# Graph attention on eight cores: who makes the low halves of the probabilities

## The chip, the cores and the metric

The program runs on the eight cores of one Trainium2 chip. Every core runs the same instructions on its own data, without talking to the others; the host lays the inputs out and joins the results. The metric is the device time of the slowest core in microseconds (us), the median of several executions. Each core has TensorE (matmuls, whose results go to PSUM), VectorE, ScalarE, GpSimd, which does not touch PSUM, and SyncE, which here only issues DMAs. They run side by side and wait for each other through semaphores.

## The reference

Four layers follow each other on x, 4096 nodes of 128 features. The change touches the third, attention over a graph with two heads:

```
q = (x @ Wq).reshape(N, HEADS, DH)          # N = 4096, HEADS = 2, DH = 64
k = (x @ Wk).reshape(N, HEADS, DH)
v = (x @ Wv).reshape(N, HEADS, DV)
scores = jnp.einsum('nhd,mhd->hnm', q * SCALE, k)
scores = jnp.where(adj[None, :, :] > 0, scores, NEG_INF)
attn = jax.nn.softmax(scores, axis=-1)
sat = jnp.einsum('hnm,mhd->nhd', attn, v).reshape(N, V_DIM)
out = jnp.concatenate([sat[:SIZE_U] @ weightr, sat[SIZE_U:] @ weightd], axis=0) + bias
return leaky_relu(out, 0.01)
```

x is normalised before the layer and the result added to x after it. Before it come another graph attention and a mixture of experts, behind it causal attention with gates and a feed-forward layer.

## The kernel before, in words

`stage_graph_attention` (line 932) computes the layer. The queries are cut into 8 chunks (NC) of 512 columns (CW), and each chunk into 64 units (U): two heads by 32 blocks of 128 keys. Unit u of chunk c has the running number n = 64c + u. For each unit

- TensorE makes the transposed scores in one of two PSUM slots of `ga_pt`: two matmuls of queries and keys as sums of two 16-bit parts (lines 1346 and 1348) and four that add the mask (line 1351);
- ScalarE takes the exponential into `ga_probs`, 32-bit, four slots (PSL; line 1255), and rounds it to 16 bits into `ga_probs_hi`, seven slots (HSL; line 1259). This is the unit's *high*;
- the *low*, what the rounding lost, is the difference of the two, in 16 bits, in `ga_probs_lo`, seven slots. GpSimd makes it (line 1097) or VectorE (line 1176). GpSimd has all units of chunk 0 and of the later chunks those whose n is not a multiple of three; VectorE has the rest (`POOL_EVERY`, `on_pool`, lines 947 and 1065). Two semaphores count them, and `low_done(c, u)` (line 1070) names the one and the count that tell of a unit's low;
- TensorE adds high times values to `ga_poA` (line 1361), three units behind the scores, and, again later and for several units in a row, the unit's *tail*: four matmuls with the low or a column of ones into `ga_poB` (lines 1374, 1376, 1377). A tail waits for its low and then counts the unit as used. A group of tails stands at each turn to the maxima, with every unit at least 3.3 places back (TAIL).

A softmax needs the maximum of each row first. For the next chunk, TensorE makes the plain scores for 128 queries and 1024 keys at a time into one of two PSUM slots of `ga_pm` (lines 1303 and 1304), and VectorE adds the mask and reduces them in one operation (line 1116). This is a *maximum*, 32 per chunk (16 for each head); those of chunk 0's second head fall within chunk 0, which has 48. VectorE also converts the adjacency matrix from integers to masks, 16 times per chunk (line 609; the data come by DMA into two slots), turns the maxima into a row of the score matmul (lines 1121 to 1135) and, at the head of the next chunk, makes the outputs of the last (lines 1145 to 1161 and 96).

The order of all this is one list. `schedule()` gives each item a place in units of time: scores of u at t0 + u, low at t0 + u + 1.3, values at t0 + u + 3.4, maxima and conversions at even steps, outputs behind each head. The list is sorted once, and TensorE, VectorE and ScalarE each take from it the items that concern them, in its order. A slot of `ga_pt` is free when its exponential is done, one of `ga_pm` when its reduction is done, one of `ga_probs` when its low is done, and one of the other two when the unit is used. GpSimd has no list: it takes its units by number, each when high and exponential are there.

Of the kernel before, what the change touches and what calls it, by code (L numbers as in the profile page):

```python
# [13 lines left out]
ALU = mybir.AluOpType  # L14
# [13 lines left out]
NC = N // CW  # L28
# [903 lines left out]
def stage_graph_attention(k, gm, a):  # L932
# [6 lines left out]
    PSL = 4  # L939
    HSL = 7  # L940
    LAG = 3
    TAIL = 3.3
    U = H * NT
    KB = DH + 2
    ROW = 96
    BR = ROW + 1
    POOL_EVERY = 3
    PP = 4
    FILLED = 8
    with ExitStack() as ctx:  # L950
# [55 lines left out]
        with ExitStack() as ps_ctx:  # L1006
# [6 lines left out]
            def schedule():  # L1013

                at = [(-100 + n, "item", 0, n) for n in range(ITEMS + 1)] + [(-98.8 + n, "low_item", 0, n) for n in range(ITEMS + 1)]
                for m in range(QN):
                    q = m % CT * 4 + m // CT
                    for h, start in ((0, -96.5 + 2.0 * m), (1, 1.0 + 1.8 * m)):
                        at += [(start, "score_max", 0, ((h,), q)), (start + 0.8, "max", 0, (h, q))]
                at += [(-64.0, "row", 0, 0), (29.6, "row", 0, 1)]  # L1020
                step = (U - 6.0) / (H * QN)
                APART = 1.1
                for c in range(NC):
                    t0 = c * U
                    for u in range(U):
                        at += [(t0 + u, "scores", c, u), (t0 + u + 1.3, "low", c, u), (t0 + u + LAG + 0.4, "values", c, u)]
                    ends = [t0 + (h + 1) * NT - 1 + LAG + 0.45 for h in range(H)]
                    if c == NC - 1:
                        turns = [t0 + 4.0 * i + 0.1 for i in range(2, U // 4)]
                    else:  # L1030
                        turns = [t0 + 0.51 + H * q * step for q in range(QN + 2)]
                    first = 0
                    for turn in sorted(turns + ends):
                        behind = [u for u in range(first, U) if t0 + u + TAIL <= turn or (turn in ends and u < (ends.index(turn) + 1) * NT)]
                        if turn not in ends:
                            behind = [u for u in behind if u < NT or turn > ends[0]]
                        if behind:
                            at += [(turn, "tails", c, (first, behind[-1] + 1))]
                            first = behind[-1] + 1
                    for h in range(H):  # L1040
                        end = t0 + (h + 1) * NT - 1 + LAG
                        at += [(end + 0.5, "lone", c, h), (end + 0.6, "sums_out", c, h), (end + 4.0, "output", c, h)]
                    at += [(t0 + NT + LAG + 4, "add_output", c, 0)]
                    at += [(t0 + U + LAG + 2 + 2 * i, "add_output", c, i) for i in (1, 2, 3)]
                    at += [(t0 + U + LAG + 9, "stats", c, 0)]
                    for q in range(QN if c >= 1 else 0):
                        start = t0 - U + 0.5 + H * q * step
                        if c == 1:
                            start = 4.2 + 7.2 * q if q < 4 else 31.2 + 2.55 * (q - 4)
                        at += [(start - 2.5, "convert", c, q), (start, "score_max", c, (range(H), q))]  # L1050
                        at += [(start + 0.05 + h * APART, "max", c, (h, q)) for h in range(H)]
                    if c >= 1:
                        at += [(t0 - 3.2, "row", c, 0), (t0 - 2.2, "row", c, 1)]
                firsts = [a[0] for a in at if a[1] == "score_max" and a[2] >= 1]
                at = [(next((s + APART + 0.1 for s in firsts if s < a[0] < s + APART + 0.1), a[0]), *a[1:]) if a[1] in ("output", "row") else a
                      for a in at]
                return [p[1:] for p in sorted(at, key=lambda p: p[0])]
# [4 lines left out]
            scored, reduced = k.sem("ga_scored"), k.sem("ga_reduced")  # L1062
            mcol, lone_in = k.sem("ga_mcol"), k.sem("ga_lone_in")
            trans, probs, highs, used = k.sem("ga_trans"), k.sem("ga_probs_done"), k.sem("ga_highs"), k.sem("ga_probs_used")
            on_pool = [n for n in range(NC * U) if n < U or n % POOL_EVERY]
            lows_pool, lows_dve = k.sem("ga_lows_pool"), k.sem("ga_lows_dve")
            out_done, moved_a, moved_b = k.sem("ga_out"), k.sem("ga_moved_a"), k.sem("ga_moved_b")
            steps = k.sem("ga_steps")

            def low_done(c, u):  # L1070

                n = c * U + u
                before = sum(1 for x in on_pool if x <= n)
                return (lows_pool, before) if n in on_pool else (lows_dve, n + 1 - before)

            with nc.Block() as block:
                @block.sync
# [8 lines left out]
                @block.gpsimd  # L1086
                def _(pool):
                    for n, (tile, value) in enumerate((
                            (ones_row, 1.0), (V[:, :, :, 2 * DH:2 * DH + 1], 1.0), (We2[:, :, :, D:D + 1], 0.0),
                            (We[0:DH, :, :, D:D + 1], 0.0), (We[DH:BR], 0.0), (We[DH:DH + 1, :, :, D:D + 1], 1.0),  # L1090
                            (We[BR - 1:BR, :, :, D:D + 1], 1.0), (rd[:], 0.0))):
                        pool.memset(tile, value).then_inc(filled, 1)
                        pool.wait_ge(filled, n + 1)
                    for n in on_pool:
                        pool.wait_ge(highs, n + 1)
                        pool.wait_ge(probs, n + 1)
                        pool.tensor_tensor(Pl[:, n % HSL], Pr[:, n % PSL], Ph[:, n % HSL], ALU.subtract).then_inc(lows_pool, 1)  # L1097

                @block.vector
                def _(dve):  # L1100
# [65 lines left out]
                        dve.wait_ge(steps, (c + 1) * 8)  # L1166
                        k.tile_stats(dve, range(c * CT, (c + 1) * CT))

                    def low(c, u):

                        n = c * U + u
                        if n in on_pool:
                            return
                        dve.wait_ge(highs, n + 1)
                        dve.wait_ge(probs, n + 1)
                        dve.tensor_tensor(Pl[:, n % HSL], Pr[:, n % PSL], Ph[:, n % HSL], ALU.subtract).then_inc(lows_dve, 1)  # L1176

                    def low_item(n):

                        bank = banks[n % PP]  # L1180
# [25 lines left out]
                    for what, c, i in plan:  # L1206
# [11 lines left out]
                            add_output(c, i)  # L1218
                        elif what == "stats":
                            chunk_stats(c)  # L1220
                        elif what == "low":
                            low(c, i)
                        elif what == "sums_out":
                            dve.wait_ge(out_done, c * H + i + 1)
                            dve.tensor_copy(uB[:], poB[0:BR]).then_inc(moved_b, 1)
# [2 lines left out]
                def _(act):  # L1228
# [18 lines left out]
                    for what, c, i in plan:  # L1247
                        if what == "item":
                            item(i)
                        elif what == "scores":  # L1250
                            n = c * U + i
                            act.wait_ge(trans, n + 1)
                            if n >= PSL:
                                act.wait_ge(*low_done(*divmod(n - PSL, U)))
                            nc.scalar.activation(Pr[:, n % PSL], pt[:, n % 2], ACT.Exp).then_inc(probs, 1)  # L1255
                            if n >= HSL:
                                act.wait_ge(used, n + 1 - HSL)
# [7 lines left out]
                def _(pe):  # L1265
# [98 lines left out]
                    def tails(c, first, end):  # L1364

                        for u in range(first, end):
                            n, h, j = c * U + u, u // NT, u % NT
                            pe.wait_ge(*low_done(c, u))
                            if j == 0:
                                pe.wait_ge(moved_b, 1 + c * H + h)  # L1370
                            low, high, one = Pl[:, n % HSL], Ph[:, n % HSL], V[:, j, h, 2 * DH:2 * DH + 1]
# [774 lines left out]
```

## Time and profile before

| | |
|---|---|
| median of 3 runs | 1869.13 us (1868.25 to 1874.34) |
| profiled execution | 1872.08 us |
| its span, core 5, the slowest | 1869.9 us |
| cores 0 to 7 | 1867.0, 1867.3, 1868.0, 1858.2, 1853.2, 1869.9, 1868.8, 1866.1 us |
| busy over the span of core 5 | TensorE 87%, VectorE 78%, ScalarE 60%, GpSimd 56% |
| from the first exponential of the graph attention to its end | 653.6 to 1419.0 us of the span |
| in it, busy | TensorE 736.8, VectorE 579.6, ScalarE 599.6, GpSimd 446.2 us |

The span runs from a core's first instruction to its last; what lies between it and the execution's time is start and end around the program. Busy time is the union of an engine's instructions. In the rows PE is TensorE, PEld its weight loads, DVE VectorE, ACT ScalarE and POOL GpSimd; L1176 is line 1176 of the kernel. A row of waits names who waited, for whom, us in total, times and the longest. A matmul's recorded duration overlaps the next one's. "Granted clock" is the share of TensorE's full clock of 2.4 GHz in a stretch.

### The profile page before, as it was taken

To read this page: it belongs to the slowest core of one execution; us is meant where nothing else is said; L and a number is where in the kernel's file an instruction comes from. 1 tells how busy PE (TensorE), PEld (TensorE's weight loads), DVE (VectorE), ACT (ScalarE), POOL (GpSimd) and SP (SyncE) were. 2 spreads that over 40 slices of the span, in tenths; PEclk is the share of its full clock that TensorE was granted. 3 is DMA by queue.
4 is the path that set the end of the run, shared out by engine and by line. 5 is a ranking of instruction groups with operands and counts; after the bars stand their busy time and mean duration, and the time that the engine had idled before them with its cause. 6 is when DMAs were issued, how large, how long until landed. Compare 5 with 4: busy or idle time off the path is not lost. (4 is left out here: it accounts for less than half of the span.)

```text
span 1869.9 us, 36639 instructions; the slowest of 8 cores (1853.2 to 1869.9 us)
## 1 busy us (share of the span) xinstructions
PE 1633.3 (87%) x13628; PEld 1035.2 (55%) x13628; DVE 1467.8 (78%) x2772; ACT 1115.6 (60%) x1903; POOL 1055.5 (56%) x877
## 2 busy tenths in 40 slices
PE   2698888888997999899999999999997789999982
PEld 2688888887544444444444444444554356666661
DVE  4699999996677877788888878888523788888865
ACT  0155444455585577687878778778885444444441
POOL 0298888885442077555555555555562366666660
PEclk9999999998798999899999999999998899999995
DMA  6655666521222013232323232323000400000000
GB/s 192 222 167 177 181 180 175 177 68 23 68 91 64 1 57 114 80 102 79 103 69 111 70 98 74 110 72 103 13 1 28 111 1 1 1 2 1 1 1 10
DMA packets 49960, 149.66 MB, mean 80 GB/s; under 512 B 10197, under 2 KB 14357, under 8 KB 49654
## 3 DMA queue, kind: packets, MB, share of 16 engines
q1 hardware_dynamic: 49206, 145.75, 25.7%
q8 instruction: 107, 1.75, 0.4%
q0 software_dynamic: 576, 1.57, 0.3%
q14 instruction: 71, 0.58, 0.1%
HBM read 141.86 MB, written 0.26 MB: 76 GB/s over the span
## 5 line engine op out<-in xcount | busy, mean ns | idle before, releaser
L1097 POOL TENSOR_TENSOR ga_probs_lo<-ga_probs,ga_probs_hi 128x512 f16<-128x512 f32 x363 | 446.2, 1231 | 370.9 <-ACT ga_probs_hi L1259 364.2
L370 POOL TENSOR_TENSOR gat_logits<-gat_logits,gat_nm 128x512 f32<-128x512 f32 x240 | 315.0, 1346 | 96.7 <-DVE gat_logits L409 96.7
L1255 ACT ACTIVATE ga_probs<-ga_pt 128x512 f32<-128x512 f32 x512 | 300.2, 586 | 112.1 <-PE ga_pt L1351 110.5
L1259 ACT ACTIVATE ga_probs_hi<-ga_probs 128x512 f16<-128x512 f32 x512 | 323.4, 632 | 47.8 <-ACT ga_probs L1255 1.5
L1116 DVE CUSTOM_DVE_ANT_0 ga_junk<-ga_pm,ga_nm 128x1024 bf16<-128x1024 f32 x256 | 311.6, 1217 | 45.8 <-PE ga_pm L1304 41.4
L512 PE MATMUL gat_po<-gat_V,gat_probs 128*128 128x129 f32 x2048 | 283.2, 290 | 33.9 <-ACT gat_probs L469 33.9
L469 ACT ACTIVATE gat_probs<-gat_logits,gat_f2s 128x512 f32<-128x512 f32 x256 | 181.6, 723 | 179.4 <-POOL gat_logits L370 130.8
L1653 POOL TENSOR_TENSOR sa_probs_lo<-sa_probs 128x1024 f16<-128x1024 f32 (+2 forms) x192 | 216.5, 1141 | 125.2 <-ACT sa_probs L1779 124.7
L512 PEld LDWEIGHTS gat_po<-gat_V,gat_probs 128*128 128x128 f32 x2048 | 252.8, 198 | 46.9 <-ACT gat_probs L469 42.3
L1779 ACT ACTIVATE sa_probs<-sa_pt 128x1024 f32<-128x1024 f32 (+15 forms) x256 | 159.8, 625 | 177.7 <-PE sa_pt L1724 176.2
L1351 PEld LDWEIGHTS ga_pt<-identb,ga_nm 128*128 128x128 bf16 x2048 | 160.1, 98 | 125.6 <-issue 5.7
L1351 PE MATMUL ga_pt<-identb,ga_nm 128*128 128x128 bf16 x2048 | 200.5, 220 | 0.0
L1346 PE MATMUL ga_pt<-ga_qA,ga_kA 128*128 128x512 f16 x512 | 198.3, 387 | 1.4 <-DVE ga_Z L1200 0.5
L1361 PE MATMUL ga_poA<-ga_probs_hi,ga_V 128*128 128x512 f16 x512 | 197.7, 386 | 1.6 <-ACT ga_probs_hi L1259 1.4
L1348 PE MATMUL ga_pt<-ga_qB,ga_kB 66*128 66x512 f16 x512 | 197.6, 386 | 0.0
L1176 DVE TENSOR_TENSOR ga_probs_lo<-ga_probs,ga_probs_hi 128x512 f16<-128x512 f32 x149 | 112.5, 756 | 90.2 <-ACT ga_probs_hi L1259 88.1
L409 DVE SCALAR_TENSOR_TENSOR gat_logits<-gat_pr,gat_f2s,gat_rows 128x512 f32<-128x512 f32 x256 | 179.5, 738 | 4.8 <-ACT gat_probs L469 3.8
L566 DVE TENSOR_SCALAR gat_nm<-gat_adj 128x1024 bf16<-128x1024 int32 x128 | 146.5, 1147 | 19.6 <-DMA gat_adj<-in_adjT 19.6
L1374 PE MATMUL ga_poB<-ga_probs_lo,ga_V 128*32 128x512 f16 x1024 | 140.0, 387 | 4.9 <-DVE ga_probs_lo L1176 4.9
L1376 PE MATMUL ga_poB<-ga_probs_lo,ga_V 128*1 128x512 f16 x512 | 137.4, 382 | 0.0
L1377 PE MATMUL ga_poB<-ga_probs_hi,ga_V 128*1 128x512 f16 x512 | 137.4, 382 | 0.0
L1796 DVE TENSOR_REDUCE sa_mx<-sa_pm 128x1 f32<-128x512 f32 x192 | 127.5, 687 | 10.8 <-PE sa_pm L1707 7.6
(347 smaller groups left out, 2927.4 us busy)
## 6 DMA issues: line engine op xcount, KB each, us to landing
gat_adj<-in_adjT SPq DMA_DIRECT2D x128, 512.0 KB, 3.8
ga_adj<-in_adj SPq DMA_DIRECT2D x128, 512.0 KB, 3.6
in2T<-in_inlayer2T SPq DMA_DIRECT2D x1, 2048.0 KB, 10.6
sa_KS<-sa_khi SPq DMA_DIRECT2D x16, 128.0 KB
sa_QS<-sa_qhi POOLq DMA_DIRECT2D x8, 128.0 KB, 3.9
sa_KS<-sa_klo SPq DMA_DIRECT2D x8, 128.0 KB
sa_causA<-in_causal_rows SPq DMA_DIRECT2D x1, 512.0 KB
sa_QS<-sa_qlo POOLq DMA_DIRECT2D x4, 128.0 KB, 4.6
```

What stands on the lines that cost most here:

```text
L370: pool.tensor_tensor(L[:, u % LS], L[:, u % LS], NM[:, c % 2, j], ALU.add).then_inc(masked_pool, 1)
L469: nc.scalar.activation(Pr[:, u % PSL], L[:, u % LS], ACT.Exp, bias=g.f2s[:, 0, j:j + 1]).then_inc(probs, 1)
L512: mm = nc.tensor.matmul(po[:, c % 2, t, 0:D + 1], Pr[:, u % PSL, t * P:(t + 1) * P], g.V[:, j, :], start=(j == 0 and t % 2 == 0), stop=Fal ...
L1097: pool.tensor_tensor(Pl[:, n % HSL], Pr[:, n % PSL], Ph[:, n % HSL], ALU.subtract).then_inc(lows_pool, 1)
L1116: dve.tensor_tensor_reduce(junk[:], pm[:, i % 2], NM[c % 2][:, q // 4, keys], 1.0, -2 * BIG, ALU.add, ALU.max, mx[:, c % 2, h, q // 4, q % ...
L1255: nc.scalar.activation(Pr[:, n % PSL], pt[:, n % 2], ACT.Exp).then_inc(probs, 1)
L1259: nc.scalar.activation(Ph[:, n % HSL], Pr[:, n % PSL], ACT.Copy).then_inc(highs, 1)
L1346: nc.tensor.matmul(pt[:, n % 2], kA[:, h, j * P:(j + 1) * P], qA[:, h, queries], start=True, stop=False, skip_group_check=True)
L1348: nc.tensor.matmul(pt[:, n % 2], kB[0:KB, h, j * P:(j + 1) * P], qB[0:KB, h, queries], start=False, stop=False, skip_group_check=True)
L1351: mm = nc.tensor.matmul(pt[:, n % 2, t * P:(t + 1) * P], NM[c % 2][:, t, j * P:(j + 1) * P], k.identb[:], start=False, stop=(t == CT - 1), ...
L1361: nc.tensor.matmul(poA[:], V[:, j, h, 0:2 * DH], Ph[:, n % HSL], start=(j == 0), stop=(j == NT - 1), skip_group_check=True)
L1653: eng.tensor_tensor(Pl[:, u % PSL, :, o:OWN], Pr[:, u % PSL, :, o:OWN], high(u, o), ALU.subtract).then_inc(done, 1)
```

## The change

GpSimd makes the lows of all 512 units, VectorE none. The item "low" leaves the list, and the function and the branch that served it on VectorE go. One semaphore, `ga_lows`, counts the lows in order of n; ScalarE, before it writes a slot of `ga_probs`, and TensorE, before a tail, each wait for this one.

```diff
-    POOL_EVERY = 3
...
                     for u in range(U):
-                        at += [(t0 + u, "scores", c, u), (t0 + u + 1.3, "low", c, u), (t0 + u + LAG + 0.4, "values", c, u)]
+                        at += [(t0 + u, "scores", c, u), (t0 + u + LAG + 0.4, "values", c, u)]
...
-            on_pool = [n for n in range(NC * U) if n < U or n % POOL_EVERY]
-            lows_pool, lows_dve = k.sem("ga_lows_pool"), k.sem("ga_lows_dve")
+            lows = k.sem("ga_lows")
...
-            def low_done(c, u):
-
-                n = c * U + u
-                before = sum(1 for x in on_pool if x <= n)
-                return (lows_pool, before) if n in on_pool else (lows_dve, n + 1 - before)
...
-                    for n in on_pool:
+                    for n in range(NC * U):
                         pool.wait_ge(highs, n + 1)
                         pool.wait_ge(probs, n + 1)
-                        pool.tensor_tensor(Pl[:, n % HSL], Pr[:, n % PSL], Ph[:, n % HSL], ALU.subtract).then_inc(lows_pool, 1)
+                        pool.tensor_tensor(Pl[:, n % HSL], Pr[:, n % PSL], Ph[:, n % HSL], ALU.subtract).then_inc(lows, 1)
...
-                    def low(c, u):
-
-                        n = c * U + u
-                        if n in on_pool:
-                            return
-                        dve.wait_ge(highs, n + 1)
-                        dve.wait_ge(probs, n + 1)
-                        dve.tensor_tensor(Pl[:, n % HSL], Pr[:, n % PSL], Ph[:, n % HSL], ALU.subtract).then_inc(lows_dve, 1)
...
                             if n >= PSL:
-                                act.wait_ge(*low_done(*divmod(n - PSL, U)))
+                                act.wait_ge(lows, n - PSL + 1)
...
-                            pe.wait_ge(*low_done(c, u))
+                            pe.wait_ge(lows, n + 1)
```

What this moves on VectorE at the head of chunk 1 (line 1116 is a maximum, 609 a conversion, 1158, 1161 and 96 the output of chunk 0; 1176 a low). Before:

```order
L1158 SCALAR_TENSOR_TENSOR ga_Z<-ga_Z 128x512
L1176 TENSOR_TENSOR ga_probs_lo<-ga_probs,ga_probs_hi 128x512
L1161 TENSOR_TENSOR X<-X,ga_Z 128x512
L1116 ISA ga_junk,ga_mx<-ga_pm,ga_nm 128x1024
L1116 ISA ga_mx 128x1
L96 BN_STATS ln_bn<-X 128x6 x4
L1176 TENSOR_TENSOR ga_probs_lo<-ga_probs,ga_probs_hi 128x512
L609 TENSOR_SCALAR ga_nm<-ga_adj 128x1024
L1116 ISA ga_junk,ga_mx<-ga_pm,ga_nm 128x1024
```

The same place after (the lines are 8 fewer: 1150 for 1158, 1153 for 1161, 1108 for 1116):

```order
L1150 SCALAR_TENSOR_TENSOR ga_Z<-ga_Z 128x512
L1153 TENSOR_TENSOR X<-X,ga_Z 128x512
L1108 ISA ga_junk,ga_mx<-ga_pm,ga_nm 128x1024
L1108 ISA ga_mx 128x1
L96 BN_STATS ln_bn<-X 128x6 x4
L609 TENSOR_SCALAR ga_nm<-ga_adj 128x1024
L1108 ISA ga_junk,ga_mx<-ga_pm,ga_nm 128x1024
```

Two lows are gone from between the output, the maxima and the conversion; nothing else changes its place. On TensorE, a maximum and a group of tails in chunk 1, with the semaphores waited for. Before:

```order
L1303 MATMUL ga_pm<-ga_kB,ga_qA 128x512 [waits ga_reduced]
L1304 MATMUL ga_pm<-ga_kA,ga_qA 128x512
L1374 MATMUL ga_poB<-ga_probs_lo,ga_V 32x512 [waits ga_lows_dve]
L1374 MATMUL ga_poB<-ga_probs_lo,ga_V 32x512
L1376 MATMUL ga_poB<-ga_probs_lo,ga_V 1x512
L1377 MATMUL ga_poB<-ga_probs_hi,ga_V 1x512
L1374 MATMUL ga_poB<-ga_probs_lo,ga_V 32x512 [waits ga_lows_pool]
```

After:

```order
L1284 MATMUL ga_pm<-ga_kB,ga_qA 128x512 [waits ga_reduced]
L1285 MATMUL ga_pm<-ga_kA,ga_qA 128x512
L1355 MATMUL ga_poB<-ga_probs_lo,ga_V 32x512 [waits ga_lows]
L1355 MATMUL ga_poB<-ga_probs_lo,ga_V 32x512
L1357 MATMUL ga_poB<-ga_probs_lo,ga_V 1x512
L1358 MATMUL ga_poB<-ga_probs_hi,ga_V 1x512
L1355 MATMUL ga_poB<-ga_probs_lo,ga_V 32x512 [waits ga_lows]
```

The matmuls keep their order, and each tail has one wait as before, on the one semaphore. GpSimd's instructions here are one kind, line 1097 before and 1089 after:

```order
L1097 TENSOR_TENSOR ga_probs_lo<-ga_probs,ga_probs_hi 128x512 x363
```

```order
L1089 TENSOR_TENSOR ga_probs_lo<-ga_probs,ga_probs_hi 128x512 x512
```

The 149 units more are the former VectorE's, each in its place by number.

## Rows read from the trace of the kernel before

**Rows 1.** chunks by windows: length, busy us (instructions), granted clock, DMA share, GB/s
```profile
653.60:760.40 106.80, 97.96 (x820) 44.77 (x818) 82.31 (x134) 75.45 (x130) 76.09 (x63) 0.97 0.26 80
760.40:858.70 98.30, 94.02 (x820) 45.02 (x816) 79.22 (x126) 75.01 (x132) 53.90 (x43) 0.97 0.28 87
...
954.80:1047.20 92.40, 91.21 (x820) 44.36 (x816) 79.43 (x128) 74.91 (x132) 53.61 (x43) 1.00 0.30 92
...
1333.30:1419.00 85.70, 83.39 (x758) 42.49 (x756) 22.72 (x36) 73.51 (x131) 50.41 (x43) 1.00 0.01 1
```

**Rows 2.** waits in chunks 1 to 6: who <- whom, us, times, longest us
```profile
DVE ga_probs_lo L1176 <- ACT ga_probs_hi L1259: 38.7, 33, 3.2
...
PE ga_pm L1303 <- DVE ga_mx L1116: 12.4, 12, 2.8
...
PE ga_poB L1374 <- DVE ga_probs_lo L1176: 4.9, 4, 2.0
...
PEld ga_poB L1374 <- POOL ga_probs_lo L1097: 2.5, 8, 0.4
...
ACT ga_probs L1255 <- POOL ga_probs_lo L1097: 0.3, 2, 0.2
```

**Rows 3.** VectorE in order of time, head of chunk 1: start us, us, instruction
```profile
777.25 1.65 DVE L1176 TENSOR_TENSOR ga_probs_lo<-ga_probs,ga_probs_hi 128x512 f16<-128x512 f32 x1
...
782.31 1.16 DVE L1176 TENSOR_TENSOR ga_probs_lo<-ga_probs,ga_probs_hi 128x512 f16<-128x512 f32 x1
783.39 1.64 DVE L609 TENSOR_SCALAR ga_nm<-ga_adj 128x1024 bf16<-128x1024 int32 x1
784.95 1.21 DVE L1116 CUSTOM_DVE_ANT_0 ga_junk<-ga_pm,ga_nm 128x1024 bf16<-128x1024 f32 x1
```

**Rows 4.** TensorE in order of time, same place; idle before in brackets
```profile
786.23 0.60 PE L1303 MATMUL ga_pm<-ga_kB,ga_qA 64*128 64x512 f16 x1 [2.85 <-DVE ga_mx L1116]
```

**Rows 5.** VectorE, then TensorE, in order of time at the end of chunk 2
```profile
944.60 1.28 DVE L1176 TENSOR_TENSOR ga_probs_lo<-ga_probs,ga_probs_hi 128x512 f16<-128x512 f32 x2
...
945.33 0.39 PE L1374 MATMUL ga_poB<-ga_probs_lo,ga_V 128*32 128x512 f16 x2 [1.98 <-DVE ga_probs_lo L1176]
```

**Rows 6.** low clock windows in chunks 1 to 6, first and last
```profile
785.50:792.30 6.80, 6.07 (x30) 2.45 (x31) 4.25 (x8) 1.73 (x3) 1.85 (x2) 0.50 0.52 157
...
1232.70:1236.10 3.40, 3.40 (x19) 1.58 (x17) 0.29 (x1) 2.37 (x4) 1.15 (x1) 0.50 0.02 5
```

**Rows 7.** cores; then window sums: core 5 (line 1176 alone), core 6
```profile
core 6: 1868.8 us, clock 0.952
...
sum 572.90, DVE 97.09; mean DVE 16.18
...
sum 565.30, PE 549.11 PEld 266.38 DVE 473.60 ACT 449.21 POOL 320.33; mean PE 91.52 PEld 44.40 DVE 78.93 ACT 74.87 POOL 53.39
```

**Rows 8.** groups in chunks 1-6: busy us, mean ns, idle us, releaser
```profile
L609 DVE TENSOR_SCALAR ga_nm<-ga_adj 128x1024 bf16<-128x1024 int32 x95 | 93.2, 981 | 5.0 <-PE ga_pt L1351 5.0
...
L1097 POOL TENSOR_TENSOR ga_probs_lo<-ga_probs,ga_probs_hi 128x512 f16<-128x512 f32 x257 | 319.7, 1246 | 254.1 <-ACT ga_probs_hi L1259 250.0
```

**Rows 9.** the same two groups in chunk 0
```profile
L609 DVE TENSOR_SCALAR ga_nm<-ga_adj 128x1024 bf16<-128x1024 int32 x17 | 16.3, 956 | 2.5 <-PE ga_pt L1351 2.5
...
L1097 POOL TENSOR_TENSOR ga_probs_lo<-ga_probs,ga_probs_hi 128x512 f16<-128x512 f32 x63 | 76.1, 1214 | 83.0 <-ACT ga_probs_hi L1259 81.4
```

**Rows 10.** the conversion, line 609, in chunks 1 to 6: ns min/median/max
```profile
L609 DVE TENSOR_SCALAR ga_nm<-ga_adj x95: 678/871/1651, 761.7 to 1317.9; 128x1024 bf16<-128x1024 int32 x95
```

**Rows 11.** ScalarE's copies of two successive units in chunk 7
```profile
1362.92 0.63 ACT L1259 ACTIVATE ga_probs_hi<-ga_probs 128x512 f16<-128x512 f32 x1
...
1364.13 0.63 ACT L1259 ACTIVATE ga_probs_hi<-ga_probs 128x512 f16<-128x512 f32 x1
```

**Rows 12.** GpSimd's lows, chunk 3, units 55 and 56; TensorE's tail
```profile
1037.22 2.37 POOL L1097 TENSOR_TENSOR ga_probs_lo<-ga_probs,ga_probs_hi 128x512 f16<-128x512 f32 x2 [2.43 <-ACT ga_probs_hi L1259]
...
1039.32 0.38 PE L1377 MATMUL ga_poB<-ga_probs_hi,ga_V 128*1 128x512 f16 x1
```

More of the change, by code:

```diff
@@ L1220, in _ @@
                             chunk_stats(c)
-                        elif what == "low":
-                            low(c, i)
                         elif what == "sums_out":
```

## The prediction

> **What bounds the kernel now.** I first read the table of cores: all eight are within 17 us of each other, so a saving counts only as far as the slowest core shares it; core 5 is profiled, and core 6 with 1868.8 us is right behind it [rows 7]. Then the windows, cut where ScalarE starts a chunk's first exponential [rows 1]. The reader is to see that TensorE is busy for 91 to 94 us of a chunk of 92 to 98 us: it bounds the stage. GpSimd has the lows of all 64 units in chunk 0 and is busy there for 76 us; in chunks 1 to 6, with 42 or 43 units each, for 54 us. VectorE is busy for about 79 us of each chunk up to the sixth and for 23 us in chunk 7, where it has no maxima.
>
> The chunks are not alike: chunk 3 takes 92.4 us and chunk 1 98.3 us for the same matmuls. The waits say why [rows 2]. In chunks 1 to 6 TensorE stands idle for 12.4 us because VectorE has not yet reduced a slot of the maxima, and for 4.9 us because a low that VectorE makes is not there when its tail's turn comes: 17.3 us in all, one behind another on the engine that bounds the stage. For a low of GpSimd no matmul waits; the weight loads name it 8 times for 2.5 us, at most 0.4 us each.
>
> VectorE in order of time shows the mechanism. At the head of chunk 1 it works without a pause, with two lows of 1.65 and 1.16 us between the maxima and conversions (a third, of 0.69 us, stands a little ahead), and the reduction at 784.95 us comes late [rows 3]; TensorE idles for 2.85 us for it [rows 4]. The same stall stands in chunk 4. At the end of chunk 2, and again of chunk 5, a low starts on VectorE at 944.60 us behind a chain of small operations, and the tail waits 1.98 us [rows 5]. Every third unit is VectorE's, 64 is not a multiple of three, so the pattern comes back every three chunks: chunks 3 and 6 have the kind phase.
>
> A second cost hangs on the stalls. In four stretches of chunks 1 to 6 core 5 has a granted clock of 0.50, that is 1.2 instead of 2.4 GHz: 6.8, 3.4, 6.8 and 3.4 us [rows 6]. Each begins during one of those stalls or within 1 us behind it. Core 6 has one of 6.8 us there and core 5 20.4 us in all; their sums over the six chunks differ by 572.9 - 565.3 = 7.6 us [rows 7], about half of the 13.6 us of difference.
>
> **The change, part by part.** VectorE loses the lows of chunks 1 to 7, 127 of them with 97.1 us in chunks 1 to 6 [rows 7]. It also loses a head-of-line wait: its lows wait 38.7 us for ScalarE's high part, up to 3.2 us at once, with maxima queued behind [rows 2]. Some 16 us of busy time and 6 us of waiting go from each chunk's queue.
>
> *Late lows, 4.9 us.* GpSimd's low of chunk 3's unit 55 starts at 1037.22 us and takes 1.16 us or so (two in 2.37 us), and its tail runs at 1039.32 us [rows 12]: 0.9 us to spare, the tightest last low of a group of tails in chunks 1 to 6; the others have 1.2 us and more. So with GpSimd on every unit, a tail waits only where GpSimd falls 0.9 us behind. I take the whole 4.9 us as gone; both ends are 0 and 4.9.
>
> *Late reductions, 12.4 us.* The three lows ahead of the stall of 2.85 us are together 3.5 us of VectorE, more than the stall; the two stalls of this kind, 5.7 us, should go. The other ten share 6.7 us. They stand where a low lies just ahead, too, but VectorE's remaining work may be held up longer (next), so I leave half of them, 3.4 us. Gone: 9.0 us, between 0 and 12.4.
>
> *What GpSimd's longer work costs VectorE.* A conversion takes 0.68 us at best and 1.65 us at worst, mean 0.98 us [rows 8, 10]; the one at 783.39 us takes 1.64 us [rows 3]. The long ones overlap a low of GpSimd. If each of 16 conversions and some ten other such operations per chunk waited fully, this would be 16 x 0.67 + 10 x 0.6 = 17 us, all that the lows gave back. But chunk 0 already runs GpSimd on all units, with 48 maxima instead of 32, and there a conversion takes 0.956 us and a low 1.214 us, no more than 0.981 and 1.246 us in chunks 1 to 6 [rows 8, 9]. By that row the cost is near nothing, and it is the nearest row. The Trainium skill (SBUF — State Buffer, Who interferes with whom) says that a VectorE instruction with two SBUF inputs, or in a 2-port mode, and a GpSimd instruction exclude each other for the whole of the one that has the ports. By that rule the trace agrees, the removed lows were themselves such operations, and less is fought over than before.
>
> *GpSimd's own pace.* ScalarE makes a unit every 1.21 us when nothing holds it [rows 11]; GpSimd needs 2.37 / 2 = 1.19 us [rows 12]. It keeps up by a hair within a burst and catches up where TensorE turns to maxima: a chunk of 91 us is 1.42 us per unit. With 64 x 1.246 = 80 us it is busy for 88% of the chunk. ScalarE waits for a low four units back, today 0.3 us in two waits on GpSimd [rows 2]; I cost it at nothing, as the low is then three units late at least. Were GpSimd held up by 0.68 us for each of 26 operations of VectorE, a chunk would take 64 x 1.19 + 26 x 0.68 = 94 us, and most of the gain would be gone.
>
> *The waits.* The order of TensorE's and ScalarE's instructions does not move; one semaphore stands for two, and each waits as often as before. Behind the waiting tail on TensorE stand the next values and scores, as before. Zero. Chunk 7 is ScalarE's (1.21 us a unit) and its last low was GpSimd's already: zero, up to 0.5 us slower if the unit before it holds GpSimd up. Chunk 0 and the other stages have no edit: zero.
>
> *The clock.* Where the stalls go, I expect some of the slow stretches to go with them, and credit half of what they cost: on core 6, 6.8 us at half the rate cost 3.4 us, so 1.7 us; on core 5, 10.2 us, so 5.1 us.
>
> **The sum.** Core 5: 1869.9 - 4.9 - 9.0 - 5.1 = 1850.9 us. Core 6 has the same stalls and fewer slow stretches: 1868.8 - 13.9 - 1.7 = 1853.2 us, and becomes the slowest. The span falls by 16.7 us. The profiled execution took 1872.1 us, 2.2 us beyond its span and 3.0 us above the median of 1869.1 us; on the median's scale this is 1852.4 us. A floor: chunk 3 has 92.4 us and about 1.2 us of waits on VectorE left in it, so a chunk without any is 91.2 us; core 6 would save 565.3 - 6 x 91.2 = 18.1 us, and the median come to about 1850 us, or 1847 us if slow stretches elsewhere thin out too.
>
> **The rivals.**
> First, *the freed time is eaten*: GpSimd, busy for 80 instead of 54 us, holds VectorE's conversions and two-input operations up, and its maxima stay as late as now. For it: conversions of 1.64 us exist [rows 3]. Against it: chunk 0 [rows 9]. Only the late lows are saved: 1868.8 - 4.9 = 1863.9 us of span, 6 us less, so 1863.1 us. The Trainium skill (Perfetto Trace Analysis, Optimizing Scalar/DVE Operations) warns that moving work between GpSimd and VectorE might not help, since they share a read port; it would make this rival the forecast, and so far the trace bears it out only in single operations.
> Second, *GpSimd becomes late at the tails*, the case of slower. A chunk has some 18 groups of tails, and each needs its last low within 0.9 to 3 us. If VectorE held GpSimd up twice in a burst (1.36 us), each of the groups would wait about 0.45 us: 8 us a chunk, against 3.5 us saved, that is 6 x 4.5 = 27 us more, less where slack is 3 us: about 1880 us. It decides once the lateness at the last low of a group passes roughly 0.9 us + 3.5/18 = 1.1 us. Against it: GpSimd's mean low in chunk 0 is 1.214 us, and no tail there waits.
> Third, *everything goes*: no wait on VectorE is left and the clock stays up: 1848 us.
>
> **How the numbers follow.** Forecast (1850 to 1858 us) 0.70, all gone 0.11, eaten 0.13, late tails 0.06. A difference of 0.3%, 5.6 us, is about what a measurement of this kernel can tell from no change: the line is at 1863.5 us. The eaten case lies on it, so I give half of it to each side: faster 0.87, within 0.07, slower 0.06. The range of 8 in 10 is 1846 to 1863 us; the forecast's own is 1850 to 1858 us.
>
> **What would show it.** VectorE busy for 62 to 66 us per middle chunk, GpSimd for 78 to 82 us. Chunks 1 to 6 alike at 91 to 92 us, no three-chunk pattern. No wait of TensorE for a low above 0.4 us, and waits for reductions of 2 to 5 us instead of 12.4 us. Fewer stretches at 0.50 between chunks 1 and 6. Conversions at a mean near 1.0 us; near 1.6 us means the first rival. A mean low of GpSimd near 1.4 us, and tails waiting for it, means the second. I am wrong if the stalls at the head of chunks 1 and 4 stay although no low stands there.

## The result, and the profile after

The changed kernel takes 1843.2 us (median of 4 runs, 1840.5 to 1845.5); the forecast was 1852.4 us, with 1846 to 1863 us for the range. The ratio to the kernel before is 0.985 (95% interval 0.983 to 0.988); another set of executions gave 0.9845 (0.983 to 0.986). So the change is a gain of 1.5%, clear of the noise. The direction and the cause were forecast rightly; the size was not. On the medians the kernel gained 26 us (1869.1 to 1843.2; the ratio makes it 27.5 us) where 16.7 us were forecast, and 1843.2 us lies below the whole range. Some executions ran in a slower state of the chip, at a lower granted clock on several cores; they are in no ratio given here.

The windows of the chunks, from the changed kernel's slowest core (length, busy us and instructions of TensorE, its weight loads, VectorE, ScalarE, GpSimd, granted clock, DMA):

```profile
654.70:761.60 106.90, 97.77 (x818) 45.10 (x820) 82.81 (x134) 75.35 (x129) 76.10 (x63) 0.97 0.24 80
761.60:852.10 90.50, 90.47 (x818) 43.97 (x816) 67.25 (x105) 74.82 (x131) 79.39 (x64) 1.00 0.30 94
...
942.60:1033.10 90.50, 90.47 (x818) 44.07 (x816) 69.88 (x106) 74.81 (x131) 79.48 (x64) 1.00 0.30 94
...
1304.60:1390.30 85.70, 83.42 (x758) 42.59 (x756) 7.62 (x14) 73.53 (x131) 75.76 (x65) 1.00 0.01 1
```

Against [rows 1]: each of chunks 1 to 6 takes 90.5 us, on this core and within 0.1 us on the seven others, and TensorE is idle in them for 0.03 us. The pattern of three is gone, and so is every stretch of slow clock in them. Chunk 7 is what it was, and chunk 0 too, within the 103 to 108 us that it takes on one core or another. GpSimd is busy for 79.5 us of 90.5, VectorE for 67 to 70 us.

The waits in chunks 1 to 6 of the changed kernel (who <- whom, us, times, longest us):

```profile
DVE ga_junk L1108 <- PE ga_pm L1285: 101.8, 85, 2.2
...
PEld ga_pm L1284 <- DVE ga_mx L1108: 5.8, 22, 0.3
PEld ga_poB L1355 <- POOL ga_probs_lo L1089: 5.7, 18, 0.4
...
ACT ga_probs L1236 <- POOL ga_probs_lo L1089: 0.3, 2, 0.2
```

Against [rows 2]: no matmul waits for VectorE or GpSimd any more; the 12.4 and the 4.9 us are gone. Only weight loads still name them, for 0.4 us at most, beside running matmuls. The waiting has turned round: VectorE waits 101.8 us for TensorE's plain scores.

The two groups of [rows 8] after, and the conversion's ns min/median/max, the row that answers to [rows 10]:

```profile
L609 DVE TENSOR_SCALAR ga_nm<-ga_adj 128x1024 bf16<-128x1024 int32 x95 | 106.2, 1118 | 5.5 <-PE ga_pt L1332 5.5
...
L1089 POOL TENSOR_TENSOR ga_probs_lo<-ga_probs,ga_probs_hi 128x512 f16<-128x512 f32 x384 | 476.7, 1251 | 66.7 <-ACT ga_probs_hi L1240 56.7
...
L609 DVE TENSOR_SCALAR ga_nm<-ga_adj x95: 687/1100/1595, 763.0 to 1288.3; 128x1024 bf16<-128x1024 int32 x95
```

A low of GpSimd costs what it did (1.251 us against 1.246), but a conversion is held up more often: mean 1.118 against 0.981 us, 13 us more of VectorE over six chunks. VectorE in order of time at the place of [rows 3], the head of chunk 1:

```profile
777.46 1.53 DVE L1153 TENSOR_TENSOR X<-X,ga_Z 128x512 f32<-128x512 f32 x1
778.92 1.21 DVE L1108 CUSTOM_DVE_ANT_0 ga_junk<-ga_pm,ga_nm 128x1024 bf16<-128x1024 f32 x1
780.06 0.08 DVE L1108 DVE_READ_ACCUMULATOR2_ANT ga_mx<- 128x1 f32 x1
780.06 0.86 DVE L96 BATCH_NORM_STATS2 ln_bn<-X 128x6 f32<-128x128 f32 x4
780.84 0.84 DVE L609 TENSOR_SCALAR ga_nm<-ga_adj 128x1024 bf16<-128x1024 int32 x1
781.61 1.21 DVE L1108 CUSTOM_DVE_ANT_0 ga_junk<-ga_pm,ga_nm 128x1024 bf16<-128x1024 f32 x1
782.75 0.07 DVE L1108 DVE_READ_ACCUMULATOR2_ANT ga_mx<- 128x1 f32 x1
784.08 1.23 DVE L1108 CUSTOM_DVE_ANT_0 ga_junk<-ga_pm,ga_nm 128x1024 bf16<-128x1024 f32 x1 [1.25 <-PE ga_pm L1285]
```

From the output's last addition to the end of the reduction behind the conversion it takes 5.4 us, and VectorE then waits 1.25 us for TensorE. Before, the same way began with

```profile
778.82 1.64 DVE L1161 TENSOR_TENSOR X<-X,ga_Z 128x512 f32<-128x512 f32 x1
```

and ended at 784.95 + 1.21 = 786.16 us [rows 3], so it took 7.3 us, and TensorE waited 2.85 us.

### The profile page after: what moved, and what is told of

It reads as the page before. It is cut to its first block and busy times, and to the rows that moved or that the text cites. A ratio compares the mean times of both kernels' runs of the same rounds, so it can differ in the third digit from the quotient of the medians.

```text
span 1840.2 us, 36639 instructions; the slowest of 8 cores (1831.2 to 1840.2 us)
## 1 busy us (share of the span) xinstructions
PE 1618.0 (88%) x13628; PEld 1028.4 (56%) x13628; DVE 1392.5 (76%) x2623; ACT 1113.6 (61%) x1903; POOL 1235.9 (67%) x1026
## 5 line engine op out<-in xcount | busy, mean ns | idle before, releaser
L1089 POOL TENSOR_TENSOR ga_probs_lo<-ga_probs,ga_probs_hi 128x512 f16<-128x512 f32 x512 | 628.6, 1236 | 157.0 <-ACT ga_probs_hi L1240 142.7
L609 DVE TENSOR_SCALAR ga_nm<-ga_adj 128x1024 bf16<-128x1024 int32 x128 | 139.9, 1098 | 7.9 <-PE ga_pt L1332 7.6
L1688 PE MATMUL sa_pm<-sa_KS,sa_QS 96*128 96x512 f16 x320 | 126.0, 397 | 11.0 <-PEq L1474 7.5
```

## Where the time came from

Core 5 spent 572.9 us in chunks 1 to 6 before; a core now spends 543.0 us. The difference of 29.9 us splits like this. The recorded idle of TensorE, 17.3 us in 16 waits. To each of these comes what the record hides: a matmul's duration is recorded as 0.38 us, but the next one follows after 0.22 us, so an idle stretch is counted from 0.16 us too late. TensorE of the kernel before, in order of time, in chunk 3:

```profile
990.60 0.39 PE L1303 MATMUL ga_pm<-ga_kB,ga_qA 64*128 64x512 f16 x1
990.61 0.39 PE L1304 MATMUL ga_pm<-ga_kA,ga_qA 64*128 64x512 f16 x1
991.66 0.39 PE L1303 MATMUL ga_pm<-ga_kB,ga_qA 64*128 64x512 f16 x1 [0.67 <-DVE ga_mx L1116]
```

The matmuls of lines 1303 and 1304 are recorded side by side. 991.66 - 990.60 = 1.06 us between two starts where 0.22 us would do: 0.84 us are lost, and 0.67 us are recorded. 16 x 0.16 = 2.6 us, so 19.9 us. And the slow clock: 20.4 us at half the rate [rows 6], 10.2 us. Together 30.1 us. The same sum for core 6, which had 6.8 us of slow clock: 16.0 us recorded, 2.6 us hidden, 3.4 us of clock, 22.0 us; measured 565.3 - 542.9 = 22.4 us. On the other six cores the sum closes to within 1.2 us. It is an estimate and not exact to better than some 2 us: in the phase experiment below, 6.1 + 12 x 0.16 = 8.0 us of waits stand against 10.1 us of lost time.

The mean of the eight cores fell by 568.6 - 543.0 = 25.6 us in these chunks and by 1864.8 - 1836.0 = 28.8 us over the span. The 3.2 us outside chunks 1 to 6 lie mostly behind them. The lows are not shown to be their cause: the kernel of the phase experiment, with VectorE's lows still there, takes as little time behind chunk 6 as the changed one (536.7 and 536.4 us in the mean of the cores, against 539.0 us before). What causes them is not settled.

## The experiments

In all of them the rows are of chunks 1 to 6 of the slowest core. All eight cores agree to within 1.1 us on the length of the six together where no slow clock is in them. The kernels of the experiments but the last three were executed once each; what is compared is the length of the six chunks and the waits, core by core.

**VectorE's lows in the kind phase.** The kernel before, with nearly the same number of lows on VectorE (132 instead of 128 in chunks 1 to 6) at other units: in each chunk units 0, 3, 6 and so on.

```diff
-            on_pool = [n for n in range(NC * U) if n < U or n % POOL_EVERY]
+            on_pool = [n for n in range(NC * U) if n < U or n % U % POOL_EVERY]
```

> The kernel before, except that VectorE has the lows of units 0, 3, 6, ... of each of the chunks 1 to 7, as chunks 3 and 6 had them, instead of every third unit of the whole run. If what decides is where a low lies in VectorE's queue, all of chunks 1 to 6 take 92.0 to 92.5 us (they took 92 to 98 us before, 90.5 us after the change), together 552 to 555 us, and TensorE waits for VectorE some 1 us per chunk; no stretch of the clock at 0.50 in chunks 1 to 6, as no stall reaches 1.3 us. The rival, that a chunk's other work decides (conversions, outputs), keeps the pattern of three: about 565 us for the six.

Its windows of chunks 1 and 2, their sum, and its waits:

```profile
762.70:855.00 92.30, 91.12 (x818) 44.35 (x816) 78.67 (x126) 74.65 (x131) 52.90 (x43) 1.00 0.32 92
855.00:947.10 92.10, 91.20 (x820) 44.34 (x816) 79.50 (x128) 74.87 (x132) 52.10 (x42) 1.00 0.32 93
...
sum 553.10, PE 546.87 PEld 266.23 DVE 474.68 ACT 448.43 POOL 313.56; mean PE 91.14 PEld 44.37 DVE 79.11 ACT 74.74 POOL 52.26
...
PE ga_pm L1303 <- DVE ga_mx L1116: 6.1, 12, 0.7
```

Every chunk takes 92.0 to 92.3 us, 553.1 us together against 565 to 573, with four lows more on VectorE than before. Where the lows stand in the queue costs 12 to 20 us; having them there at all, even in the kind phase, costs the other 10. No wait exceeds 0.7 us, no tail waits for a low, and the clock stays at 1.00 on every core. The whole kernel took 1853.9 us.

**Half of VectorE's lows.**

```diff
-    POOL_EVERY = 3
+    POOL_EVERY = 6
```

> The kernel before with every sixth instead of every third unit of chunks 1 to 7 on VectorE. If the stalls grow with VectorE's total load, about half of the 22 to 30 us over six chunks of 90.5 us remain: 554 to 558 us for chunks 1 to 6. If a stall needs particular lows (two or three in VectorE's busy stretch at the head of a chunk, or one behind the chain of small operations), most are gone and single ones stay whole: 545 to 551 us, with a wait of about 2 us for a low in one or two chunks.

```profile
759.40:1308.70 549.30, 545.09 (x4899) 265.04 (x4899) 436.55 (x693) 448.87 (x781) 397.20 (x320) 1.00 0.30 91
...
PE ga_pm L1303 <- DVE ga_mx L1116: 4.0, 10, 0.9
```

The six take 549.0 us (549.3 on the slowest core), within the second case's 545 to 551 us: the large stalls needed particular lows. But no wait for a low of about 2 us was left whole, as I had expected with it; ten small waits for reductions remain. 1849.6 us.

**VectorE busy, with no low on it.** The changed kernel, with an operation on VectorE at each place where a low stood (every third unit of chunks 1 to 7). Nobody waits for it; it reads two constant tiles.

```diff
+                        dve.tensor_tensor(dj[:], d32[:, 0:384], d16[:, 0:384], ALU.subtract).then_inc(lows_idle, 1)
```

> The changed kernel (GpSimd makes all lows) plus, on VectorE at each place where a low stood, an idle subtraction of 384 columns with two SBUF inputs, that waits for nothing and that nobody waits for. It takes VectorE about 0.55 us, or up to 1.6 us when GpSimd holds it up. If the late reductions came from VectorE's time, TensorE waits 6 to 12 us for reductions in chunks 1 to 6 (12.4 us before, 0 after), chunks 1 and 4 are again the longest, and the six take 550 to 558 us. If they came from VectorE waiting for the high part at the head of its queue, they stay at 0 to 2 us and the six at 543 to 545 us. Either way no tail waits for a low.

```profile
PE ga_pm L1304 <- DVE ga_mx L1112: 24.1, 23, 3.2
...
L1177 DVE TENSOR_TENSOR ga_dj<-ga_We,ga_V 128x384 f16<-128x384 f32 x128 | 132.1, 1032 | 0.8
L609 DVE TENSOR_SCALAR ga_nm<-ga_adj 128x1024 bf16<-128x1024 int32 x95 | 121.0, 1273 | 2.9 <-PE ga_pt L1352 2.9
```

The late reductions come back without any wait for a high part and without a tail that needs a low, and much worse than before: 24.1 us, 580 us for the six, slow clock of 14 to 24 us on all cores, 1880.2 us, slower than the kernel before. I had expected at most 558 us. The reason is in the second row. The operation takes 0.54 us at its fastest and 1.03 us in the mean, more than the old low with its 512 columns (0.766 us), and conversions rise from 1.118 to 1.273 us. So this kernel does not give VectorE the old load but a third more (132.1 us against 97.1 us). GpSimd has now the units that were VectorE's too and is busy for 490.6 of the 580 us, so VectorE's operation meets it nearly always.

**The same, with one input.** A reduction over 512 columns of one tile instead.

```diff
+                        dve.tensor_reduce(dj[:].bitcast(F32)[:, 0:1], d32, AX.X, ALU.max).then_inc(lows_idle, 1)
```

> As the one with an idle subtraction, but a reduction of 512 columns with one SBUF input (about 0.6 us) in its place. If the time that VectorE and GpSimd hold each other up is a large part of what a low costs, the reduction takes 0.6 us everywhere and TensorE waits at most half as long as with the subtraction: 0 to 4 us. If plain time in the queue is what costs, both give the same waits within 2 us.

```profile
PE ga_pm L1304 <- DVE ga_mx L1112: 6.4, 6, 1.4
...
L1177 DVE TENSOR_REDUCE ga_dj<-ga_We 128x1 f32<-128x512 f32 x128 | 86.6, 677 | 0.8
L609 DVE TENSOR_SCALAR ga_nm<-ga_adj 128x1024 bf16<-128x1024 int32 x95 | 104.7, 1102 | 4.9 <-PE ga_pt L1352 4.9
```

It takes 0.677 us with hardly any spread (0.660 to 0.689), and conversions are as in the changed kernel. TensorE waits 6.4 us, a quarter; the six take 550.4 us (550.7 us on the slowest core), with no slow clock. So 87 us of plain time in VectorE's queue cost 7.4 us. The experiment before cost 30 us more, 7 to 12 us of it by the slow clock; the two operations differ in their second input, and the one with it would be the shorter of the two if nothing held it up (0.541 against 0.660 us at their fastest). So the 30 us are the price of the mutual hold-up with GpSimd and of what follows it. The expectation of at most 4 us was too low; that it would be half or less held. The Trainium skill (SBUF — State Buffer, Who interferes with whom) has it so: two SBUF inputs on VectorE collide with a GpSimd operation that reads SBUF, one input outside the 2-port modes does not. The trace agrees, 1.032 against 0.677 us.

**With the wait for the high part.** The subtraction of 384 columns, now behind the waits that a low had.

```diff
+                        dve.wait_ge(highs, n + 1)
+                        dve.wait_ge(probs, n + 1)
                         dve.tensor_tensor(dj[:], d32[:, 0:384], d16[:, 0:384], ALU.subtract).then_inc(lows_idle, 1)
```

> As the changed kernel with the idle subtraction of 384 columns on VectorE at the old places, but each one first waits for its unit's high part, as the lows did. Compared with the same without a wait: if VectorE standing still for ScalarE matters (38.7 us in 33 waits before), TensorE waits several us more for reductions, near the 12.4 us of before; if only VectorE's time matters, the waits differ by less than 2 us. No tail waits for a low, so the 4.9 us of late lows stay away in both.

```profile
PE ga_pm L1306 <- DVE ga_mx L1112: 33.3, 22, 3.3
...
L1179 DVE TENSOR_TENSOR ga_dj<-ga_We,ga_V 128x384 f16<-128x384 f32 x127 | 125.8, 991 | 24.8 <-ACT ga_probs_hi L1262 23.3 <-DVE ga_Z L1142 1.0
```

33.3 us against 24.1, and 592.2 us for the six against 580: VectorE standing still for ScalarE matters as well, 9 us of TensorE's time here for 23.3 us of waiting. 1893.4 us. This shows that both the queue's time and its head-of-line waits can reach TensorE. How the old kernel's 12.4 us divide between them is not shown, as VectorE is more loaded here than it was there.

**GpSimd with a seventh more to do.** An idle subtraction of 128 columns on GpSimd behind every third low; what follows is the changed kernel's loop with the new lines.

```diff
                         pool.tensor_tensor(Pl[:, n % HSL], Pr[:, n % PSL], Ph[:, n % HSL], ALU.subtract).then_inc(lows, 1)
+                        if n >= U and n % 3 == 0:
...
+                            pool.tensor_tensor(dj[:, 0:128], d32[:, 0:128], d16[:, 0:128], ALU.subtract).then_inc(lows_idle, 1)
```

> The changed kernel with an idle subtraction of 128 columns on GpSimd behind every third low of chunks 1 to 7 (estimate 0.3 to 0.45 us each, 21 per chunk, so 6 to 9 us: GpSimd busy for 86 to 89 us of 90.5). If GpSimd has the slack that its average shows, the six chunks stay at 543 to 545 us. If it is already at its limit in bursts, tails wait for lows and the six take 550 us or more.

The operations took 0.52 us each in the mean, a little more than expected. They overlap their neighbours in the record, so GpSimd's busy time rises from 79.5 to 87.3 us a chunk (524.1 us in the six).

Its waits, then VectorE and GpSimd in order of time in chunk 1, then the conversion's ns min/median/max:

```profile
PE ga_pm L1296 <- DVE ga_mx L1120: 5.8, 4, 1.7
PE ga_poB L1367 <- POOL ga_probs_lo L1093: 2.2, 4, 0.6
...
854.70 7.26 DVE L609 TENSOR_SCALAR ga_nm<-ga_adj 128x1024 bf16<-128x1024 int32 x1 [1.11 <-PE ga_pt L1344]
...
852.80 3.38 POOL L1093 TENSOR_TENSOR ga_probs_lo<-ga_probs,ga_probs_hi 128x512 f16<-128x512 f32 x3
856.15 0.42 POOL L1101 TENSOR_TENSOR ga_dj<-ga_We,ga_V 128x128 f16<-128x128 f32 x1
856.53 3.38 POOL L1093 TENSOR_TENSOR ga_probs_lo<-ga_probs,ga_probs_hi 128x512 f16<-128x512 f32 x3
859.88 0.42 POOL L1101 TENSOR_TENSOR ga_dj<-ga_We,ga_V 128x128 f16<-128x128 f32 x1
860.26 1.15 POOL L1093 TENSOR_TENSOR ga_probs_lo<-ga_probs,ga_probs_hi 128x512 f16<-128x512 f32 x1
862.53 1.16 POOL L1093 TENSOR_TENSOR ga_probs_lo<-ga_probs,ga_probs_hi 128x512 f16<-128x512 f32 x1 [1.12 <-ACT ga_probs_hi L1252]
...
L609 DVE TENSOR_SCALAR ga_nm<-ga_adj x95: 680/1132/7262, 765.9 to 1307.1; 128x1024 bf16<-128x1024 int32 x95
```

The six take 554 to 565 us, 11 to 22 us more than without, though GpSimd is idle for 5.8 us of every chunk. Tails wait for lows as foreseen, but only for 2.2 us. The larger part I had not foreseen: a conversion of 0.69 us takes 7.26 us. It is asked for while GpSimd works without a pause from 852.80 to 861.4 us, and ends right behind the first gap; the reductions behind it are late, and the clock drops (7 to 17 us at 0.50). 1863.1 us.

**GpSimd as busy, but not reading.** A memset of 384 columns in place of the subtraction.

```diff
-                            pool.tensor_tensor(dj[:, 0:128], d32[:, 0:128], d16[:, 0:128], ALU.subtract).then_inc(lows_idle, 1)
+                            pool.memset(dj[:], 1.0).then_inc(lows_idle, 1)
```

> The changed kernel with an idle memset of 384 columns on GpSimd behind every third low of chunks 1 to 7, in place of the idle subtraction of 128 columns. With the subtraction one conversion on VectorE took 7.26 us and TensorE stood still behind it. If VectorE starves because GpSimd's operations that read SBUF follow each other without a gap, a memset lets the conversion in: none over 1.7 us, chunks 1 to 6 at 543 to 547 us. If any occupation of GpSimd does it, conversions of several us stay and the six take 555 to 565 us.

```profile
PE ga_pm L1306 <- DVE ga_ms L1131: 3.7, 4, 1.0
PE ga_poB L1367 <- POOL ga_probs_lo L1093: 1.0, 2, 0.5
...
L609 DVE TENSOR_SCALAR ga_nm<-ga_adj x95: 687/1141/2034, 762.4 to 1292.8; 128x1024 bf16<-128x1024 int32 x95
```

The memset takes as long (0.416 us) and GpSimd is as busy (87 us per chunk), yet no conversion exceeds 2.03 us and the six take 548 to 551 us. That lies between the two cases, 1 to 4 us above the first, with small waits for the chain of small operations in place of the long ones. The starving is gone, at the same occupation of GpSimd, so occupation alone does not do it. What the two kernels differ in is whether the third operation reads SBUF. 1850.1 us.

**GpSimd overloaded.** The subtraction of 128 columns behind every low.

> The changed kernel with the same idle subtraction behind every low of chunks 1 to 7: 64 x 0.3 to 0.45 us = 19 to 29 us more per chunk, so GpSimd needs 98 to 108 us and becomes the bound. Chunks of that length, 590 to 650 us for the six, GpSimd with hardly any idle time, and ScalarE and TensorE waiting for its lows. If other engines could hide it, less; I see no way.

```profile
764.00:1438.10 674.10, 584.04 (x4898) 275.72 (x4895) 474.70 (x629) 456.99 (x782) 618.34 (x764) 0.94 0.25 74
...
PE ga_poB L1367 <- POOL ga_probs_lo L1093: 51.9, 53, 1.6
PE ga_pm L1296 <- DVE ga_mx L1120: 36.9, 10, 6.6
```

674 us for the six, above my 650, and 1996.7 us. GpSimd is still idle for 56 us of them: it does not bound alone. Conversions of up to 13.8 us stop TensorE for up to 6.6 us at a time, and 85 to 89 us run at the slow clock. This is what the second rival's late tails (51.9 us) and the first rival's held-up conversions (36.9 us) cost together once GpSimd's work passes a chunk's length.

**The changed kernel again.**

> The changed kernel itself, timed again for comparison with its variants: 1840 to 1846 us, chunks 1 to 6 of 90.5 us each.

1844.1 us (median of 4, 1841.9 to 1844.6), ratio 0.9845 (0.983 to 0.986); 90.5 us for each of the six chunks on each core.

**Rows of maxima later.** A try at what is left in chunk 0, where TensorE waits for the chain of small operations (lines 1113 to 1119).

```diff
-                at += [(-64.0, "row", 0, 0), (29.6, "row", 0, 1)]
+                at += [(-64.0, "row", 0, 0), (31.1, "row", 0, 1)]
...
-                        at += [(t0 - 3.2, "row", c, 0), (t0 - 2.2, "row", c, 1)]
+                        at += [(t0 - (1.7 if c == 1 else 3.2), "row", c, 0), (t0 - (0.7 if c == 1 else 2.2), "row", c, 1)]
```

> The changed kernel with three rows of maxima later in the list, so that TensorE has scores to do while VectorE ends the chain of small operations: the row of chunk 0's second head at 31.1 instead of 29.6, the two rows of chunk 1 at 62.3 and 63.3 instead of 60.8 and 61.8. After the change TensorE still waits for them in chunk 0 (2.11, 1.43 and 0.66 us). Expected: these waits go or fall below 0.5 us each, chunk 0 takes 99 to 101 us instead of 103.3 (106.9 with slow clock), and the low clock in chunk 0 goes as well where the waits brought it: 1836 to 1841 us against 1844. The rival, that the waits only move to the maxima behind them, leaves chunk 0 at 103 us and the time where it is.

TensorE's waits in chunk 0 of this kernel:

```profile
PE ga_pm L1284 <- DVE ga_mx L1108: 3.7, 4, 1.4
PE ga_pm L1294 <- DVE ga_ms L1119: 2.1, 2, 1.7
PE ga_pt L1327 <- issue: 1.3, 1, 1.3
PE ga_pm L1284 <- DVE ga_qB L1127: 1.2, 1, 1.2
```

Chunk 0 takes 102.5 to 104.1 us instead of 103.3 to 107.0; the waits for the chain fall from 4.2 to 2.1 us, and 2.5 us of new ones stand for them, so part of the rival came true. On six cores the slow clock in chunk 0 is gone; on cores 4 and 5 a slow stretch lies across the border to chunk 1. Chunk 1 takes 91.0 us on the six and 92.6 us on the two, instead of 90.5. Chunks 0 and 1 together fall from 196.3 to 194.7 us in the mean of the cores, and cores without slow clock in them took 193.8 us and take 193.4 to 194.5 us now. So what was won is nearly all slow clock, and the expected 99 to 101 us were missed. 1841.2 us (1840.4 to 1841.4), ratio 0.9835 (0.982 to 0.985): at the edge of the expected 1836 to 1841 us. The interval overlaps the changed kernel's, so it is the version with the lowest median, by 2 to 3 us, and not shown to be faster.

**The same step in the self-attention stage.**

```diff
-    DVE_LOWS = (1, 4, 7, 11)
+    DVE_LOWS = ()
```

> The changed kernel with the same step done in the self-attention stage: GpSimd makes the lows of all turns there, VectorE none (before: 4 of 16 per group on VectorE). If the lesson carries over whenever GpSimd has time on average, 2 to 8 us faster than the changed kernel. If GpSimd is the later one there, its lows being up to 1024 columns wide and the stage short of gaps, tails wait for it and it is 0 to 15 us slower. I hold the second for likelier.

1844.1 us (1839.1 to 1859.6), ratio 0.986 (0.981 to 0.992): no change that can be told. The stage takes 320.5 to 321.5 us on every core with and without it. TensorE lost only 0.9 us to lows there before, so there was nothing to win, and GpSimd had the time.

## Why the prediction fell short, point by point

*What bounds the stage.* Right: TensorE, with VectorE's lateness in front of it. The phase experiment shows the pattern of three to be what it was read as.

*Late lows.* All 4.9 us went, as put down; with the hidden 0.16 us for each of four waits it was 5.5 us. (On core 6, from which the forecast was taken, they were 3.7 us.) GpSimd's low was in time for every tail.

*Late reductions.* This step failed in its size. I left half of the smaller waits standing, 3.4 us, for fear of held-up conversions; nothing stayed. And 12.4 us of recorded idle cost 12.4 + 12 x 0.16 = 14.3 us. The term was 9.0 us in the sum and 14.3 us by the runs.

*What GpSimd's longer work costs VectorE.* The row of chunk 0 misled: conversions did not stay at 0.98 us but rose to 1.12 us. The sentence that less would be fought over was wrong for them. The conversion's mean rises with GpSimd's busy time per chunk: 0.98 us at 53.6 us, 1.03 us at 66.2 us (half of VectorE's lows), 1.12 us at 79.5 us. The removed lows had themselves met GpSimd seldom (0.766 us in the mean, 0.69 in the median); that this is because GpSimd had nothing to do for such a unit is the likely reason, but no run separates it. It cost nothing in time, because VectorE's queue has 101.8 us of waiting in it now.

*The clock.* Half was credited and all of it went: 3.4 us on core 6 instead of 1.7, 10.2 us on core 5 instead of 5.1. In chunks 1 to 6 they stood on no core where TensorE's longest wait was 0.7 us (phase), 0.9 us (half) or 1.45 us (one input), and on every core where it was 1.7 to 3.3 us; with 1.0 us (memset) three cores of eight had one of 3.4 us, so no length of a wait decides alone. The phase experiment keeps the work and moves VectorE's lows, and the slow clock goes with the waits: it is a cost of the stalls. This step was right in its direction and half in its size.

*The slowest core.* This step failed too. I subtracted from core 6 because it was the slowest but one and had little slow clock. But which core is last changes from run to run: the stage before ends between 645 and 657 us, on any core. After the change core 6 was the second fastest, with 1832.9 us, and core 1 the slowest. The gain that counts is that of the mean core, 25.6 us in the stage. In numbers: the forecast was a slowest span of 1853.2 us and it came to 1840.2 us, 13.0 us less. On core 6 chunks 1 to 6 gave 22.4 us instead of 15.6 us, which is 6.8 us of it, from the reductions and the clock; the other 6.2 us are the choice of the core and what lies outside these chunks.

*The floor.* 91.2 us for a chunk without waits was chunk 3 less its recorded idle; two of these waits hide 0.3 us more, and a further 0.4 us stood in short gaps between matmuls, too short to be counted as idle, whose cause is not shown. The changed kernel's chunk is 90.5 us. With 91.2 us the floor came out at 1847 to 1850 us, and the range ended at 1846 us, 3 us above the result.

*The rivals.* That everything goes was given 0.11 and is what happened, further out than its 1848 us. The first rival is real as a mechanism: with an idle subtraction on VectorE the kernel took 1880.2 us, with a one-input reduction in its place 1850.1 us. In the changed kernel it did not bite, as VectorE has no such operation for every third unit and waits for TensorE itself. The second did not appear either, and 8 us more of GpSimd per chunk brought only 2.2 us of late tails; what 8 us more did bring was the first rival's held-up conversions.

*The signs.* The pattern of three went, GpSimd's 78 to 82 us and the missing waits for lows came as said. VectorE's 67 to 70 us (62 to 66 said), the chunks of 90.5 us (91 to 92), the waits for reductions of nothing (2 to 5 us) and the conversion's 1.12 us (near 1.0) did not.

## What to carry to other kernels

Where the bounding engine waits for two others in turn, add up the recorded waits, add for each what the record hides and the slow clock that follows it, and weigh first the case that all of it goes; here all of it went when the engine in front lost a fifth of its work, and with half of that load still there (the sixth of the units) 6 of 26 us were left. Take the mean over the cores for the gain, not the core that happened to be last. Before giving GpSimd the last of its free time, look at what VectorE must do beside it: here the gaps between GpSimd's operations were what VectorE's conversions lived on.

## What the runs showed of the hardware

A conversion on VectorE (32-bit integers to bf16, 1024 columns, 0.69 us alone) can be starved for 7.26 us, and in the overloaded kernel for 13.8 us, by GpSimd subtractions of 1.15 and 0.42 us that follow each other without a gap; it was not let in between two of them. A very short gap is enough: in the changed kernel GpSimd also works in bursts of 14 us, but there gaps of 0.05 us stand between lows, some 190 times in the six chunks, and the longest conversion took 1.60 us; it ran behind such a gap. While the conversion of 7.26 us waited, each of GpSimd's operations was recorded as starting 0.03 us before the end of the one before it. With a memset of 0.42 us after every third subtraction the longest was 2.03 us. I had expected it to wait for one operation at most, 1.65 us as in [rows 10]. The Trainium skill (SBUF — State Buffer, SBUF: two separate sides) says that whichever starts first has the port pair for the whole instruction and the other fully blocks; the trace agrees on the blocking (7.26 us for an operation of 0.69 us), and shows GpSimd's next operation going ahead of a VectorE operation that already waits.
